# New positions in the order of work for units 2 to 8: experts of unit 3 spread out, preparation of unit 7 later and denser

**Profiler page.** One profiled execution on the slowest core, in us unless ns is written; L12 is line 12 of the kernel. 1 busy time (PEld: TensorE's weight loads), 2 busy tenths in 40 slices (PEclk: granted clock), 3 DMA queues, 4 the chain that ended last, 5 costly groups with the idle time before them and its releaser, 6 DMA issues.

```text
span 844.5 us, 13469 instructions
## 1 busy us (share of the span) xinstructions
PE 815.6 (97%) x4431; PEld 310.6 (37%) x4431; DVE 669.5 (79%) x1317; ACT 504.1 (60%) x1077; POOL 364.5 (43%) x762
## 2 busy tenths in 40 slices
PE   8899999999999998999999999999999999999995
PEld 4333344334333342332323232233344334355553
DVE  6889997697679758876889999989987787674266
ACT  3266664475457636755788777767764475475541
POOL 2563427714442364445532735515151734343532
PEclk9799999999999999999999999999999999999998
DMA  3454302110110011020010322303102200000000
GB/s 106 138 138 128 101 5 57 38 58 9 35 38 2 5 41 37 3 64 17 3 49 33 85 73 54 102 2 99 54 11 68 76 2 14 1 4 13 1 14 13
DMA packets 24700, 37.83 MB, mean 45 GB/s; under 512 B 6464, under 2 KB 22080, under 8 KB 23048
## 3 DMA queue, kind: packets, MB, share of 16 engines
q1 hardware_dynamic: 24053, 35.95, 15.0%
q10 hardware_dynamic: 579, 1.03, 0.3%
HBM read 27.03 MB, written 9.11 MB: 43 GB/s over the span
## 4 chain that ended last, share of the span: by engine, by line
PE 80%; DVE 14%; issue 2%; ACT 2%; POOL 2%; DMA 0%; POOLq 0%; ACTq 0%; DVEq 0%
PE ps_out L961 17%; PE ps L900 15%; PE ps L934 13%; PE ps L1035 12%; DVE maxes L1154 9%; PE ps L1020 7%; PE ps L856 3%; PE ps_out L950 2%; PE ps L1027 2%; PE ps L922 2%; PE ps L866 1%; PE ps L998 1%; ACT probs L1359 1%; PE ps L1011 1%; PE ps L986 1%
## 5 line engine op out<-in xcount | busy, mean ns | idle before, releaser
L1359 ACT ACTIVATE probs<-ps 128x512 f32<-128x512 f32 x768 | 414.3, 598 | 225.2 <-PE ps L934 203.7
L1154 DVE TENSOR_REDUCE maxes<-ps 128x1 f32<-128x512 f32 x768 | 479.8, 681 | 53.7 <-PE ps L900 51.5
L900 PE MATMUL ps<-k_aug,q_aug 72*128 72x512 bf16 (+1 forms) x768 | 247.7, 386 | 4.3 <-issue 2.5
L934 PE MATMUL ps<-q_aug,k_aug 75*128 75x512 bf16 (+1 forms) x704 | 231.6, 383 | 2.4 <-DVE maxes L1154 0.9
L961 PE MATMUL ps_out<-probs,v_aug 128*18 128x512 f32 x1408 | 185.6, 599 | 3.0 <-ACT probs L1359 2.1
L900 PEld LDWEIGHTS ps<-k_aug,q_aug 72*128 72x128 bf16 (+1 forms) x768 | 64.9, 97 | 169.2 <-issue 117.0
L1035 PE MATMUL ps<-w,hidden 128*128 128x512 f32 x256 | 118.7, 596 | 0.0
L934 PEld LDWEIGHTS ps<-q_aug,k_aug 75*128 75x128 bf16 (+1 forms) x704 | 59.0, 97 | 131.4 <-issue 83.8
L1251 DVE TENSOR_TENSOR prod<-ps,gate 128x512 f32<-128x512 f32 x56 | 38.7, 691 | 53.6 <-PE ps L1035 43.0
L1471 POOL TENSOR_SCALAR max_parts<-maxes 128x16 bf16<-128x16 f32 (+1 forms) x38 | 11.0, 290 | 141.7 <-DVE maxes L1154 141.5
L1551 POOL TENSOR_TENSOR prod<-prod 128x512 f32<-128x512 f32 x28 | 35.5, 1267 | 76.9 <-DVE prod L1251 57.4
(11 more groups left out here) (159 smaller groups left out, 770.1 us busy)
## 6 DMA issues: line engine op xcount, KB each, us to landing
q_aug<-qk_parts SPq DMA_DIRECT2D x7, 1152.0 KB
k_aug<-qk_parts SPq DMA_DIRECT2D x21, 384.0 KB
qk_parts<-parts SPq DMA_DIRECT2D x48, 128.0 KB, 2.3
q_aug<-qk_parts SPq DMA_DIRECT2D x11, 288.0 KB
k_aug<-qk_parts SPq DMA_DIRECT2D x24, 96.0 KB
qk_parts<-parts SPq DMA_DIRECT2D x24, 64.0 KB, 2.0
X<-in_x_dram SPq DMA_DIRECT2D x4, 256.0 KB, 4.3
w<-in_ffn_W_experts_dram SPq DMA_DIRECT2D x2, 512.0 KB, 4.2
```

Source lines behind the costliest of these rows:

```text
L900: pe.matmul(bank(use[i]), q_aug[p0:p1, r, at, qt * 128:(qt + 1) * 128], k_aug[p0:p1, r, at, :], start=True, stop=True).then_inc(bank_full[ ...
L934: pe.matmul(bank(use[i]), k_aug[p0:p1, r, at, kt * 128:(kt + 1) * 128], q_aug[p0:p1, r, at, :], start=True, stop=True).then_inc(bank_full[ ...
L1154: dve.tensor_reduce(maxes[:, u % 2, qt, at:at + 1], full(use[0]), AX.X, ALU.max).then_inc(bank_free[use[0][0]], 1)
L1359: act.activation(probs[:, step % P_RING, c:c + exp_run(u), :], both(use), ACT.Exp, scale=scale)\
```

**Timings so far.**

- time, median of 3: 844.42 us
- the profiled execution: time, span: 846.46 us, 844.5 us
- granted clock, mean: 0.985
- TensorE busy: 815.6 us (97%)
- VectorE busy: 669.5 us (79%)
- ScalarE busy: 504.1 us (60%)
- GpSimd busy: 364.5 us (43%)
- chain that ended last: PE 80%, DVE 14%, issue 2%, ACT 2%, POOL 2%

**Computes.**

```python
def _ffn_ref(src, ...):                       # layers 0 and 2
    q, k, v = ...                             # 16 heads of 8, rope on q and k
    attn = softmax(einsum('bhqd,bhkd->bhqk', q, k) / sqrt(8))
    sa = einsum('bhqk,bhkd->bhqd', attn, v) ... @ Wo
    x = _rmsnorm(src + sa, norm1_w)
    shared = _swiglu(flat @ W_shared_in) @ W_shared_out
    # router: a group by argmax, the top 2 of its 4 experts, weights w
    h = _swiglu(flat @ W1_shared)
    for e in range(E):                        # 8 experts
        routed = routed + h @ W2_experts[e] * w[:, e:e + 1]
    return _rmsnorm(x + (shared + routed), norm2_w)

x = x + 0.5 * _ffn_ref(_layernorm(x), ...)
x = x + _attn_ref(_layernorm(x), ...)         # 16 heads of 4
x = x + 0.5 * _ffn_ref(_layernorm(x), ...)
```

**Patch.** It replaces the positions of PREP_5 to PREP_8 and of POST_2 to POST_5, and five values of MAX_LATE (units 4, 5, 9, 10 and 12). No operation, shape or buffer is changed.

```diff
@@ -229,14 +229,14 @@
           "v_project": [32], "stack": [35, 81]}
 PREP_4 = {"norm_stats": [-1], "norm_apply": [12], "x_transpose": [15], "qk_project": [23, 31], "qk_split": [23, 45],
           "v_project": [19], "stack": [34, 45]}
-PREP_5 = {"norm_stats": [9], "norm_apply": [13], "x_transpose": [19], "qk_project": [29, 41], "qk_split": [39, 49],
-          "v_project": [40], "stack": [44, 55]}
-PREP_6 = {"norm_stats": [5], "norm_apply": [10], "x_transpose": [13], "qk_project": [18, 33], "qk_split": [26, 40],
-          "v_project": [16], "stack": [27, 47]}
-PREP_7 = {"norm_stats": [8], "norm_apply": [12], "x_transpose": [20], "qk_project": [21, 35], "qk_split": [28, 44],
-          "v_project": [28], "stack": [43, 59]}
-PREP_8 = {"norm_stats": [-11], "norm_apply": [4], "x_transpose": [4], "qk_project": [24, 36], "qk_split": [25, 40],
-          "v_project": [31], "stack": [35, 51]}
+PREP_5 = {"norm_stats": [9], "norm_apply": [15], "x_transpose": [19], "qk_project": [35, 43], "qk_split": [40, 49],
+          "v_project": [68], "stack": [50, 57]}
+PREP_6 = {"norm_stats": [4], "norm_apply": [9], "x_transpose": [10], "qk_project": [19, 36], "qk_split": [31, 36],
+          "v_project": [14], "stack": [45, 47]}
+PREP_7 = {"norm_stats": [22], "norm_apply": [28], "x_transpose": [33], "qk_project": [39, 47], "qk_split": [40, 48],
+          "v_project": [36], "stack": [42, 61]}
+PREP_8 = {"norm_stats": [-10], "norm_apply": [0], "x_transpose": [1], "qk_project": [24, 35], "qk_split": [27, 58],
+          "v_project": [31], "stack": [41, 73]}
 PREP_9 = {"norm_stats": [8], "norm_apply": [9], "x_transpose": [19], "qk_project": [22, 35], "qk_split": [24, 44],
           "v_project": [24], "stack": [38, 67]}
 PREP_10 = {"norm_stats": [-7], "norm_apply": [-1], "x_transpose": [17], "qk_project": [27, 36], "qk_split": [37, 38],
@@ -251,16 +251,16 @@
           "rms_apply1": [15], "x1_transpose": [18], "logits": [20], "mlp_up": [20, 22, 26, 26],
           "router": [23, 23, 23, 27, 28, 28, 28, 29], "shared_out": [31], "expert": [32, 32, 33, 38, 45, 46, 49, 53],
           "rms_apply2": [63], "ffn_out": [72]}
-POST_2 = {"heads_out": [4, 4], "heads_transpose": [7], "out_project": [12], "rms_stats": [17, 60],
-          "rms_apply1": [19], "x1_transpose": [24], "logits": [32], "mlp_up": [27, 27, 34, 38],
-          "router": [32, 34, 34, 37, 42, 42, 44, 45], "shared_out": [43], "expert": [45, 45, 47, 48, 50, 50, 50, 54],
-          "rms_apply2": [63], "ffn_out": [65]}
-POST_3 = {"heads_out": [3, 3], "heads_transpose": [4], "out_project": [7], "rms_stats": [12, 63], "rms_apply1": [17],
-          "x1_transpose": [20], "logits": [22], "mlp_up": [27, 27, 30, 34],
-          "router": [24, 24, 25, 29, 39, 42, 43, 45], "shared_out": [38], "expert": [44, 46, 46, 49, 49, 51, 54, 55],
-          "rms_apply2": [67], "ffn_out": [68]}
-POST_4 = {"heads_out": [4, 4], "heads_transpose": [7], "out_project": [16], "attn_out": [31]}
-POST_5 = {"heads_out": [4, 8], "heads_transpose": [11], "out_project": [15], "attn_out": [31]}
+POST_2 = {"heads_out": [3, 4], "heads_transpose": [7], "out_project": [12], "rms_stats": [15, 60],
+          "rms_apply1": [21], "x1_transpose": [24], "logits": [33], "mlp_up": [26, 27, 30, 42],
+          "router": [35, 37, 43, 44, 45, 45, 47, 49], "shared_out": [47], "expert": [47, 50, 50, 50, 50, 52, 55, 55],
+          "rms_apply2": [63], "ffn_out": [63]}
+POST_3 = {"heads_out": [3, 3], "heads_transpose": [4], "out_project": [7], "rms_stats": [10, 72], "rms_apply1": [13],
+          "x1_transpose": [20], "logits": [22], "mlp_up": [23, 27, 33, 34],
+          "router": [23, 23, 25, 31, 38, 41, 42, 42], "shared_out": [39], "expert": [42, 47, 50, 55, 59, 62, 66, 67],
+          "rms_apply2": [77], "ffn_out": [77]}
+POST_4 = {"heads_out": [3, 7], "heads_transpose": [11], "out_project": [16], "attn_out": [28]}
+POST_5 = {"heads_out": [3, 3], "heads_transpose": [7], "out_project": [20], "attn_out": [42]}
 POST_6 = {"heads_out": [3, 4], "heads_transpose": [6], "out_project": [15], "attn_out": [30]}
 POST_7 = {"heads_out": [4, 8], "heads_transpose": [17], "out_project": [19], "attn_out": [46]}
 POST_8 = {"heads_out": [3, 3], "heads_transpose": [6], "out_project": [10], "rms_stats": [11, 73],
@@ -283,7 +283,7 @@
            "x1_transpose": [37], "logits": [43], "mlp_up": [54, 59, 65, 69],
            "router": [72, 80, 87, 101, 101, 102, 104, 110], "shared_out": [81], "expert": [70, 82, 93, 103],
            "expert_add": [116, 130, 144, 163], "finish": [165, 174]}
-MAX_LATE = [39, 33, 23, 18, 16, 17, 22, 24, 24, 21, 16, 13, 13]
+MAX_LATE = [39, 33, 23, 18, 10, 18, 22, 24, 24, 17, 17, 13, 14]
 ROWS_LATE = 5
 WEIGH_LATE = 2
 TAIL_BUSY = [(7, 2), (10, 6), (12, 6), (15, 3)]
```

**Estimate beforehand.** TensorE sets the pace from 344 to 392 us; VectorE shares the bound in unit 5's exps, 392 to 448. Terms -2.1 + 1.4 - 1.0 - 0.7 = -2.4 us give 842.0 us, 8 times in 10 between 837.0 and 847.5.

**Outcome.** Run time stayed within half a per cent, down by 0.31%.

The changed kernel takes 842.59 us, the median of 9 runs; the kernel before takes 845.15 us, the median of 9 runs in the same session. The ratio is 0.9969, with a 95% interval of 0.9958 to 0.9979: about 2.6 us less. Two of the nine runs of the changed kernel took 861.0 and 861.5 us, at a mean granted clock (the share of full speed that TensorE was given) of 0.961 and 0.962, and are left out of the ratio, while none of the 92 runs of the kernel before in this document took more than 848.75 us; the other seven lie between 841.98 and 843.08 us, at 0.990 to 0.992.

The account below looks back on a forecast made before the run.

Parts of the forecast that it names:

- Spreading the experts: Unit 3's experts, spread into unit 5's exps (392 to 448 us), fill half of TensorE's 4.14 us idle time: minus 2.1 us.
- VectorE's two more products: Two products of 0.69 us more in unit 5's exps, where VectorE is nearly full: plus 1.4 us at most.
- Unit 7's statistics: Moved from position 8 to 22, out of VectorE's fullest slices towards the emptiest: 1 us given back.
- Unit 4's earlier max tiles: Maxes starting six positions earlier may fill some of the 1.9 us of idle time in 328 to 336: minus 0.7 us.
- The way to the slower side: Unit 7's dense GpSimd splits delay ScalarE before exps, about 2.5 us lost: about 848 us; slower by over 0.3% had 0.23.

**Why the prediction was right, and where its steps missed.**

The prediction was 842.0 us with a range of 837.0 to 847.5, and the kernel took 842.59 us against 845.15 before. The sum, -2.4 us forecast and -2.6 us measured, came out nearly right, but its terms did not.

**The main cause.** The gain is a net of one stretch at half clock that is no longer there and of many small shifts of TensorE's work and waits, and no single edit carries it. In the two profiled executions, the exps of units 2 to 9 together take 2.33 us less. Of this, 1.57 us is one stretch of 3.4 us at half clock (a granted clock of 0.50) in unit 4's first 8 exps, which the kernel before had and the changed one had not. The price is read from a kernel with the same instructions there that happened to run at full clock: 9.61 us against 11.18. The other 0.76 us is order: +0.85 us in unit 2, -1.22 in unit 3, -1.35 in units 4 and 5 less that clock, +1.66 in units 6 and 7, -0.70 in units 8 and 9. The first two belong together, since five of unit 3's max tiles went from unit 3's exps to unit 2's; of the -1.22, 0.83 us is the work of unit 5's v_project, which left unit 3's exps for a place where TensorE stood waiting.

How much of the gain between the medians is clock is an estimate. The profiled execution of the kernel before took 846.46 us, its median run 845.15, and before unit 0's 16th exp the former lost 1.46 us to another half-speed stretch that the changed kernel's trace has not; without that it would be at 845.0. So a run of the median's length is likely to have the stretch in unit 4's exps and not the early one. A kernel with the same instructions up to unit 5's exps had just that in an execution of 845.51 us. That the median run had it is argued and not shown. The spread of the runs fits, but does not settle it. Of 92 runs of the kernel before, 32 took 846.4 us or more and the others 843.5 to 846.1; where the clock is on record, its mean is 0.987 for the former and 0.989 for the latter. But a kernel with the same instructions up to unit 4's exps, traced at 847.21 us, had its half-speed stretch in unit 3's exps (3.2 us longer) and none in unit 4's, so the slower third need not come from this one place.

**Spreading the experts would fill half of TensorE's 4.14 us of idle time, -2.1 us, against up to 1.4 us for VectorE's two more products.** The net of the two, -0.7 us, came in the old order, but not the 2.1 us of filled idle time. With the experts spread and unit 7's preparation moved, the stretch from unit 4's 16th exp to unit 5's last took 102.25 us, with the preparation alone moved 103.00: -0.75 us for the spreading, with TensorE idle for 3.60 us instead of 4.22. What VectorE's products cost by themselves was not measured; they take 0.69 us each as before. In whole runs even this does not show: with both edits the kernel took 845.91 us beside 845.38, ratio 1.0002. What the spreading filled is the 0.87 us of idle time in unit 4's last sixteen exps. In unit 5's first sixteen, where two of the eight groups went, VectorE had been as full as TensorE (11.19 and 10.91 of 11.70 us); TensorE stayed idle for 0.70 us there instead of 0.79, and the sixteen became 4.5 us longer. In the changed kernel the spreading, together with unit 7's preparation, is indispensable all the same. With all the other edits and the experts packed, the time is 845.98 us, and TensorE is idle for 5.76 us in that range against 3.26 with the experts spread. The other edits open holes around the packed experts, and the spreading closes them. The forecast gave the step one size in whatever order it stood, and it has none such: 0.75 us in the old one, and 2.48 us with unit 7's preparation in the new one.

**Unit 7's statistics, moved from position 8 to 22 into emptier slices of VectorE, would give back 1 us.** This step failed: they cost 0.5 us. With unit 7's preparation alone moved, the kernel took 845.78 us beside 845.38 (ratio 1.0005, interval 0.9996 to 1.0015). Its trace has 0.52 us more in unit 5's exps: VectorE's full slices had moved with the statistics, and TensorE's idle time in the second sixteen exps of unit 5 rose from 0.83 to 1.46 us.

**Unit 4's earlier max tiles would fill idle time at 328 to 336 us, -0.7 us.** The place was right, the cause wrong and the size too small. Unit 4's first 16 exps take 15.42 us instead of 17.40, thus -1.98 us, of which 1.57 us is the clock. The earlier max tiles did not do it. With only the two MAX_LATE values changed, the kernel took 846.05 us (ratio 1.0015), TensorE's idle time in the first 8 exps stayed at 1.86 us and the half-speed stretch stayed, and the exps of units 2 to 9 took 1.3 us more: tiles were moved and no idle time was filled. Most of the idle time is one hole of 1.66 us, in which TensorE does nothing. What fills it is unit 5's v_project, which the forecast had not priced: it now stands between unit 3's heads_out and heads_transpose, where TensorE waited 2.0 us for VectorE's attn and now waits 0.5 us. Moved alone, it made the kernel faster (844.02 us beside 844.71, ratio 0.9985, interval 0.9974 to 0.9995), though only by 0.2 us in its trace. Taken back alone from the changed kernel, it took the gain away (ratio 1.0011, interval 0.9989 to 1.0033); its trace accounts for 1.0 us of that, 0.83 us in unit 3's exps, and the rest is spread between runs that no trace explains.

**The way to the slower side, dense splits that hold up ScalarE in front of the exps.** It did not come. The preparation moved alone cost 0.4 us by the medians, within the uncertainty, not the 2.5 us or more; its trace has no wait of ScalarE for GpSimd in unit 5's exps, and what was lost lay with VectorE.

**What the forecast left out.** MAX_LATE of units 4 and 5 gains nothing alone, but without it the changed kernel takes 851.66 us (ratio 1.0068); its one trace is its quickest run, 845.79 us, so most of that loss is unexplained. Putting unit 2's steps and unit 5's preparation back gives 845.04 us (ratio 0.9987). Units 6 and 7 are 0.42 and 1.24 us longer, which the forecast had at zero. The sum came within 0.2 us of the truth by luck: a gain forecast for the statistics that was a loss, and a gain forecast for the max tiles that they did not bring, stand against the clock and v_project, which the forecast left out.

**What stays open.** Why a half-speed stretch comes in one execution and not in another. Of the eleven kernels traced, six have the hole in unit 4's first 8 exps, and in four of them the stretch is there too; five have no such hole, and in one of them the stretch is there. Two kernels with the same instructions up to unit 4's 16th exp differed in it, and one came with TensorE idle for 0.92 us in those 8 exps while another with 1.90 us of idle time had none. So filling the hole may make the stretch rarer, but with one trace of each kernel that is not shown, nor is it shown whether the changed kernel never has one in unit 4's exps, or only rarely. Nor was it tried which of unit 2's moved steps matter, nor what the new places of unit 6's and unit 8's preparation, of the steps after unit 4's and unit 5's attention and of the later MAX_LATE values do.

**What to carry to other kernels.**

When two engines are both near full, moving work between stretches moves the idle time along with it: look for the one place where the pacing engine stands still waiting for a chain on another engine, and put an independent step of its own exactly there, as v_project between heads_out and heads_transpose. Test the parts of a retimed schedule both alone and by leaving each out, for here most were worth nothing alone, while leaving out any of the four that were tried lost 1.5 to 8 us by the ratios, and 1.0 to 4.1 us by the traces. Look also at what an experiment holds: the spreading and unit 7's preparation moved together seemed to do nothing, and were 0.75 us gained and 0.53 us lost. And before crediting 1 or 2 us to an edit, compare the granted clock of the two traces place by place and see how the runs are spread, since one short stretch at half clock is as large, and such stretches lay elsewhere in each execution, even where nothing was edited.

**What the runs showed of the hardware.**

TensorE's granted clock fell to 0.50 (1.2 GHz of 2.4) for 3.4 us in the middle of a busy kernel. In the kernel before, it did so within 2 us of a hole of 1.66 us in which TensorE waited for VectorE, in a kernel where it is 97% busy. But it fell as well with that hole filled, in a kernel whose longest gap there was 0.37 us, and in six other kernels, two with the hole and four without, it did not fall in those exps. The same instructions took 11.2 us with the stretch and 9.6 us without. At the start, where all eleven kernels have the same order, their half-speed stretches lie differently, and unit 0's 16th exp starts between 52.8 and 55.4 us. The Trainium skill, in "TensorE: Matmul & The Clock Gate", section "What's actually happening", gives 1.2 and 2.4 GHz as the two levels, and says that the same kernel can show a different number of slow matmuls from run to run, for the start of a kernel. The traces here agree with both, and show the second in the middle of a kernel as well.
